# Three groups of set-up loads, row maxima reduced two heads at a time, warm-up products on TensorE and new step orders

## What was changed

- The 22 loads of s_ld0 become three groups with a semaphore each: six for the conditioning, five (and the small copy of cond_a) for layer 0, and ten for later (masks, position table, biases), which are now issued behind the weights of layer 1.
- ScalarE's tables from the masks, and its split of the first weights, move to later places in the set-up.
- The two copies of the identity ahead of elimination A become products of the identity with itself, and that for C moves behind the start of A.
- In layers 1 and 2 one reduction takes the maxima of two heads when their PSUM banks adjoin; all eight banks are one tensor now. The maxima are written where the transposes read them, and the negation goes: the row of ones in the key operand becomes minus one.
- `busy(n, bank)` issues n products of a bf16 identity with a 128 x 512 table, whose result is overwritten: 10 behind the set-up's weights, and those of the table FILL (its numbers add up to 35) inside the layers.
- The scaling ahead of the second norm's transposes becomes a product with a broadcast operand.
- ORDER is new for TensorE, VectorE, ScalarE and GpSimd.

```diff
@@ -44,43 +44,41 @@
 
 ORDER = {
     "tensor": """
-        1.0:xT 1.1:xT 1.0:q 1.0:k 1.1:q 1.1:k 1.1:v 1.0:smax:0-9 1.0:v 1.0:smax:10-15 1.0:probs:0-3 1.1:smax:0-1 1.0:probs:4-5
...
+        1.0:xT 1.1:xT 1.0:q 1.0:k 1.0:v 1.1:v 1.1:q 1.1:k 1.0:smax:0-15 1.0:probs:0-1 1.1:smax:0-1 1.0:probs:2-3 1.1:smax:2-3
+        1.0:probs:4-5 1.1:smax:4-5 1.0:probs:6-9 1.1:smax:6-9 1.0:pv:0-1 1.0:probs:10-11 1.1:smax:10-11 1.0:probs:12-13
...
@@ -88,6 +86,11 @@
 
 
 
+
+FILL = {
+    (1, 'probs', 2, 0): 1, (1, 'probs', 6, 0): 1, (1, 'q', 0, 0): 4, (1, 'smax', 0, 1): 2, (1, 'smax', 4, 0): 5, (1, 'smax', 12, 0):
+    8, (1, 'xT', 0, 0): 2, (2, 'probs', 4, 0): 1, (3, 'pv', 2, 1): 2, (3, 'smax', 0, 0): 1, (3, 'smax', 4, 1): 1, (3, 'smax', 12,
+    1): 1, (3, 'smax', 14, 1): 2, (3, 'wo', 0, 1): 4}
 
 ONCE = ("top", "shares")
 FI = 0.3 * 0.7
@@ -137,6 +140,12 @@
 
     def bank(self, *use):
         return self.banks[self.index[use] % len(self.banks)]
+
+    def adjoin(self, use, other):
+        return self.index[other] % len(self.banks) == self.index[use] % len(self.banks) + 1
+
+    def first_bank(self, *use):
+        return self.index[use] % len(self.banks)
@@ -189,7 +198,8 @@
         def sem(name):
             return ctx.enter_context(nc.semaphore(name))
 
-        banks = [ctx.enter_context(nc.psum_tensor(f"bank{i}", [P, 512], F32)) for i in range(8)]
+        psum = ctx.enter_context(nc.psum_tensor("psum", [P, 8, 512], F32))
+        banks = [psum[:, i, :] for i in range(8)]
 
         work = sb("work", [P, PBUF * TC * S])
         probs = work[:, :].rearrange("p (h t s) -> p h t s", h=PBUF, t=TC)
@@ -236,9 +246,8 @@
 
                 self.in_hi, self.in_lo = (own(f"in_{part}", [P, DC, S], F32R) for part in PARTS)
                 self.on, self.y = own("on", [P, DC, TB, DC, HD]), own("y", [P, TC, D])
-                self.rowmax = own("rowmax", [P, DC, LANES, HL * TC])
-                self.negs = [own(f"negs{u}", [P, HW], F32R) for u in range(DC)]
-                self.nm = [own(f"nm{u}", [HW, P], F32R) for u in range(DC)]
+                self.tops = [own(f"tops{u}", [P, HW], F32R) for u in range(DC)]
+                self.tops_t = [own(f"tops_t{u}", [HW, P], F32R) for u in range(DC)]
                 self.rz = own("rz", [P, DC, DC, TB])
                 self.stat, self.statb = own("stat", [P, 3, TC]), own("statb", [P, 3, TC])
                 self.masked = self.c1t[:, :, :].bitcast(BF16).rearrange("p a (t s) -> p a t s", t=TC)
@@ -426,10 +435,10 @@
             return ins[name].rearrange("(a d) -> a d", a=1).to_broadcast([n, ins[name].shape[0]])
 
         loads_first = [(raw, "raw"), (ident, "ident"), (below, "below")]
-        loads0 = [(raw_t, "raw_t"), (raw_t2, "raw_t2"), (cond_a, "cond_a"),
-                  (cond_w, "cond_w"), (we1, "we1"), (we2, "we2"), (be2, "be2"), (ln_gb, "ln_gb"), (pe_t, "pe_t"),
-                  (w_basis, "w_basis"), (w_outb, "w_outb"), (rank, "cond_64t"), (mask_q, "mask_q"), (mask_k, "mask_k"),
-                  (bqk, "bqk"), (w_mod[0:CA, :], "w_mod"), (rms_rows, "rms"), (w_c2, "w_c2"), (bv_rows, "bv"), (bout_rows, "bout"), (bc2_rows, "bc2")]
+        loads_cond = [(cond_a, "cond_a"), (cond_w, "cond_w"), (we1, "we1"), (ln_gb, "ln_gb"), (we2, "we2"), (be2, "be2")]
+        loads_low = [(raw_t, "raw_t"), (raw_t2, "raw_t2"), (rank, "cond_64t"), (w_basis, "w_basis"), (w_outb, "w_outb")]
+        loads0 = [(pe_t, "pe_t"), (mask_q, "mask_q"), (mask_k, "mask_k"), (bqk, "bqk"), (w_mod[0:CA, :], "w_mod"), (rms_rows, "rms"),
+                  (w_c2, "w_c2"), (bv_rows, "bv"), (bout_rows, "bout"), (bc2_rows, "bc2")]
         loads1 = [(w_out1, "w_out1"), (w_down, "w_down"), (w_out2, "w_out2")]
         s_plain, s_w_out3 = sem("s_plain"), sem("s_w_out3")
         s_staged = {name: sem(f"s_{name}") for name in ("w_in", "w_gate", "w_hid")}
@@ -552,19 +561,19 @@
                 mark[name, "signed"] = note(dve.scalar_tensor_tensor(signed[name][:], part, twice[name][:], part, ALU.mult, ALU.subtract))
 
             dve.wait_ge(s_first, 16 * len(loads_first))
-            note(dve.tensor_copy(gj["C"][:, HC:C], ident[0:HC, 0:HC]))
-            link(dve.tensor_copy(gj["A"][:, HC:C], ident[0:HC, 0:HC]))
+            link(dve.tensor_tensor(gj["A"][:, HC:C], ident[0:HC, 0:HC], ident[0:HC, 0:HC], ALU.mult))
             dve.wait_ge(s_gram, 1)
             link(dve.scalar_tensor_tensor(gj["A"][:, 0:HC], ident[0:HC, 0:HC], 1e-4, banks[7][0:HC, 0:HC], ALU.mult, ALU.add))
             note(dve.tensor_copy(cross[:], banks[7][0:HC, HC:C]))
             note(dve.scalar_tensor_tensor(start_c[:], ident[0:HC, 0:HC], 1e-4, banks[7][0:HC, C:C + HC], ALU.mult, ALU.add))
+            note(dve.tensor_tensor(gj["C"][:, HC:C], ident[0:HC, 0:HC], ident[0:HC, 0:HC], ALU.mult))
             eliminate("A")
             turn_inverse("A", inv_a_t)
             pivots_out("A")
             link(dve.reciprocal(inv_pivots[:], pivots["A"][:]))
             dve.wait_ge(s_low_out, low_out["y"])
             mark["y_over"] = note(dve.tensor_scalar(y_over[:], y[:], inv_pivots[:], None, ALU.mult))
-            dve.wait_ge(s_ld0, 16 * (len(loads0) + 1))
+            dve.wait_ge(s_ld_low, 16 * (len(loads_low) + 1))
             sign("A")
             dve.wait_ge(s_low, low["schur"])
             link(dve.scalar_tensor_tensor(gj["C"][:, 0:HC], banks[3][0:HC, 0:HC], -1.0, start_c[:], ALU.mult, ALU.add))
@@ -650,34 +659,37 @@
                         dve.transpose(of.coh[:, :, :].rearrange("p j w -> p (j w)"), of.ez).then_inc(coh_ok.of(b), 1)
                     if what == "smax":
 
+                        if n == 1 and k == 0:
+                            dve.wait_ge(s_memset, CLEARS)
+                        first = TC * (k % HALF // LANES)
+                        tops = of.tops[k // HALF][:, 0:HALF * TC].rearrange("p (g m) -> p g m", g=LANES)[:, :, first:first + TC]
+                        use, other = (n, b, f"s{k}"), (n, b, f"s{k ^ 1}")
                         if n == 3:
 
                             dve.wait_ge(*L.rowmax.at(b, max(k - 1, 0)))
-                        bank = middle.wait_filled(dve, n, b, f"s{k}")
-                        first = TC * (k % HALF // LANES)
-                        tops = of.rowmax[:, k // HALF, k % LANES, first:first + TC]
-                        if n == 3:
-
+                            bank = middle.wait_filled(dve, *use)
                             dve.memset(of.tick[:, k % 2:k % 2 + 1], 0.0)
 
                             for t in range(TC):
                                 a = dve.tensor_tensor_reduce(of.masked[:, k % 2, t, :], bank[:, t * S:(t + 1) * S], big_q[:, t, :], 1.0, 2 * BIG,
-                                                             ALU.add, ALU.max, tops[:, t:t + 1])
-                        else:
-                            a = dve.tensor_reduce(tops.rearrange("p (t a) -> p t a", a=1), bank[:, :].rearrange("p (t s) -> p t s", t=TC), AX, ALU.max)
-                        a.then_inc(L.rowmax.of(b), 1)
-                    if what == "neg":
-
-                        top = of.rowmax[:, k, :, :].rearrange("p g m -> p (g m)")
+                                                             ALU.add, ALU.max, tops[:, k % LANES, t:t + 1])
+                            a.then_inc(L.rowmax.of(b), 1)
+                        elif k % LANES == 0 and middle.adjoin(use, other):
+
+                            middle.wait_filled(dve, *other)
+                            at = middle.first_bank(*use)
+                            dve.tensor_reduce(tops.rearrange("p g (t a) -> p g t a", a=1), psum[:, at:at + LANES, :].rearrange("p g (t s) -> p g t s", t=TC), AX, ALU.max)\
+                                .then_inc(L.rowmax.of(b), LANES)
+                        elif k % LANES == 0 or not middle.adjoin(other, use):
+                            bank = middle.wait_filled(dve, *use)
+                            dve.tensor_reduce(tops[:, k % LANES, :].rearrange("p (t a) -> p t a", a=1), bank[:, :].rearrange("p (t s) -> p t s", t=TC), AX, ALU.max)\
+                                .then_inc(L.rowmax.of(b), 1)
+                    if what == "turn":
+
                         dve.wait_ge(*L.rowmax.at(b, HALF * (k + 1)))
-                        if n == 1 and b == 0 and k == 0:
-                            dve.wait_ge(s_memset, CLEARS)
-
-                        dve.tensor_scalar(of.negs[k][:, 0:HALF * TC], top, -1.0, None, ALU.mult).then_inc(L.negs.of(b), 1)
-                        dve.wait_ge(*L.negs.at(b, k + 1))
                         for w in range(QUADS):
                             part = slice(HW * w, HW * (w + 1))
-                            dve.transpose(of.nm[k][:, part].bitcast(F32), of.negs[k][part].bitcast(F32)).then_inc(L.nm.of(b), 1)
+                            dve.transpose(of.tops_t[k][:, part].bitcast(F32), of.tops[k][part].bitcast(F32)).then_inc(L.tops_t.of(b), 1)
                     if what == "pv" and k % 2 == 1:
 
                         u = k // 2
@@ -717,7 +729,7 @@
 
```

(100 more changed lines are left out.)

40 lines of the change are left out of this document (8 added, 32 removed).

## The computation

```python
# layer 0, low rank and conditioned: needs an orthogonalized 64 x 64 matrix
chol = cholesky(raw.T @ raw + 1e-4 * eye, lower=True); q = raw @ inv(chol).T
x0 = (((x @ basis.T) * c64) @ (q * signs) * rank) @ out_basis      # added to x
# layers 1, 2, 3: attention with 16 heads of 16 dimensions, over 256 positions
attn = einsum('blhd,bmhd->bhlm', q, k) / 4;  p = softmax(attn, -1)  # layer 3: masked
o = einsum('bhlm,bmhd->blhd', p, v) @ Wo.T
# layer 1 ends with x + (silu(y @ gate.T) * (y @ hid.T)) @ out.T, FF = 1024
# layer 2 adds a field from (relu(cond @ Wc1 ...)) and a coherence gate; layer 3 an RMS norm and a modulation
```

## Where the time went without the edit

| what | value |
|---|---|
| time, median of 3 runs | 266.5 us (265.15 to 267.31) |
| the profiled execution's own time | 267.77 us |
| its span on the slowest core (core 0) | 265.6 us; all cores 257.0 to 265.6 us |
| mean granted TensorE clock, core 0 | 0.912 |
| busy: TensorE (PE), VectorE (DVE), ScalarE (ACT), GpSimd (POOL) | 79%, 71%, 45%, 23% of the span |
| chain of waits that ended last, by engine | PE 49%, DVE 26%, ACT 8%, issue 6%, POOL 5%, DMA 4% |

### Profiler output for the unedited kernel

One profiled execution on the slowest core, in us unless ns is written; L12 is line 12 of the kernel. 1 busy time (PEld: TensorE's weight loads), 2 busy tenths in 40 slices (PEclk: granted clock), 3 DMA queues, 4 the chain that ended last, 5 costly groups with the idle time before them and its releaser, 6 DMA issues.

```text
span 265.6 us, 4734 instructions; the slowest of 8 cores (257.0 to 265.6 us)
## 1 busy us (share of the span) xinstructions
PE 210.7 (79%) x1519; PEld 150.9 (57%) x1519; DVE 189.5 (71%) x887; ACT 118.7 (45%) x259; POOL 62.0 (23%) x86
## 2 busy tenths in 40 slices
PE   0006979966695889879999999999989888898880
PEld 0006444524394765547999988785867566444450
DVE  2999639996459997941836569936983699989154
ACT  1000747542632172676414321575466314938931
POOL 8700020003200000030090000041390311746513
PEclk9999999996589555997999999999998999979998
DMA  2859962000037200000000230046005106000002
GB/s 62 179 85 284 305 275 83 0 1 1 1 140 263 75 1 4 0 2 2 0 2 0 106 133 2 2 164 234 0 1 198 45 2 238 2 4 2 2 0 79
DMA packets 10622, 19.81 MB, mean 75 GB/s; under 512 B 1952, under 2 KB 4196, under 8 KB 10086
## 3 DMA queue, kind: packets, MB, share of 16 engines
q1 hardware_dynamic: 10598, 19.51, 22.7%
HBM read 9.45 MB, written 0.52 MB: 38 GB/s over the span
## 4 chain that ended last, share of the span: by engine, by line
PE 49%; DVE 26%; ACT 8%; issue 6%; POOL 5%; DMA 4%; ACTq 0%; DVEq 0%; POOLq 0%
PE bank L1409 9%; DVE rowmax L667 8%; PE bank L1369 8%; PE bank L1271 7%; PE bank L1422 5%; DMA cvec<-in_cond_a 4%; ACT work L1115 4%; PE bank L1354 4%; PE bank L1391 3%; PE bank L1337 2%; DVE raw L525 2%; DVE raw L531 2%; DVE work L533 2%; DVE c1t L664 2%; PE bank L1171 2%
## 5 line engine op out<-in xcount | busy, mean ns | idle before, releaser
L1115 ACT ACTIVATE work<-bank 128x512 f32<-128x512 f32 x84 | 44.6, 615 | 16.1 <-PE bank L1354 11.6
L667 DVE TENSOR_REDUCE rowmax<-bank 128x2 f32<-128x512 f32 x64 | 39.5, 676 | 1.1 <-PE bank L1337 1.1
L1369 PE MATMUL bank<-work,vp 128*32 128x256 f32 x384 | 28.2, 432 | 1.6 <-ACT work L1138 1.3
L1337 PE MATMUL bank<-ks,qs 63*128 63x256 f32 x192 | 24.2, 345 | 5.5 <-DVE rowmax L667 1.8
L1354 PE MATMUL bank<-qs,ks 64*128 64x256 f32 x192 | 24.2, 342 | 4.8 <-DVE rowmax L667 2.7
L1354 PEld LDWEIGHTS bank<-qs,ks 64*128 64x128 f32 x192 | 15.8, 203 | 16.5 <-issue 7.1
L1337 PEld LDWEIGHTS bank<-ks,qs 63*128 63x128 f32 x192 | 17.0, 214 | 12.9 <-issue 4.7
L664 DVE CUSTOM_DVE_ANT_0 c1t<-bank,big_q 128x256 bf16<-128x256 f32 x64 | 22.9, 421 | 0.1
L686 DVE STREAM_TRANSPOSE raw<-bank 128x512 f32<-128x512 f32 x12 | 8.6, 714 | 18.9 <-PE bank L1369 18.9
L1369 PEld LDWEIGHTS bank<-work,vp 128*32 128x32 f32 x384 | 12.0, 119 | 11.6 <-issue 4.2
L891 POOL TENSOR_TENSOR work<-work,big_k 128x512 f32<-128x512 f32 x12 | 13.6, 1160 | 19.7 <-ACT work L1113 19.7
(11 more groups left out here) (250 smaller groups left out, 495.6 us busy)
## 6 DMA issues: line engine op xcount, KB each, us to landing
qs<-parts SPq DMA_DIRECT2D x18, 256.0 KB, 2.5
ks<-parts SPq DMA_DIRECT2D x18, 256.0 KB, 2.6
staged_in<-in_w_in SPq DMA_DIRECT2D x2, 768.0 KB, 8.5
parts<-in_w_gate SPq DMA_DIRECT2D x1, 1024.0 KB, 13.9
parts<-in_w_hid SPq DMA_DIRECT2D x1, 1024.0 KB, 15.8
w_down<-in_w_down SPq DMA_DIRECT2D x1, 1024.0 KB, 14.8
staged_in<-in_w_in SPq DMA_DIRECT2D x1, 1024.0 KB, 5.5
w_out<-in_w_out SPq DMA_DIRECT2D x3, 256.0 KB, 13.8
```

The costliest lines, as they stand in the source:

```text
L667: a = dve.tensor_reduce(tops.rearrange("p (t a) -> p t a", a=1), bank[:, :].rearrange("p (t s) -> p t s", t=TC), AX, ALU.max)
L1115: act.activation(tile, scores, ACT.Exp, scale=HD ** -0.5).then_inc(L.probs.of(b), 1)
L1337: m = pe.matmul(bank[h][:, t * S:(t + 1) * S], of.qs[at, column, t * P:(t + 1) * P], of.ks[at, column, :], start=True, stop=True)
L1369: m = pe.matmul(pv_bank[HW * i:HW * (i + 1), (k % 2) * S:(k % 2 + 1) * S], of.vp[:, c, DC * (j % HALF) + j // HALF, :], probs_tile(n, b, j ...
```

## Expected

The set-up was taken as bound by two eliminations run one after the other on VectorE. The sum was 266.5 - 8 - 3 - 1 - 3 - 3 + 1 = 249.5 us, predicted as 249 us with a range of 243 to 257 us.

## Timing with the edit

Slower: a run takes 3.6% more time than it did.

| | before | after |
|---|---|---|
| time, median (lowest to highest) | 265.9 us (265.15 to 267.31, 4 runs) | 275.9 us (272.26 to 276.91, 4 runs) |
| ratio of after to before (the medians alone give 1.038) | | 1.036, 95% interval 1.031 to 1.041 |
| slowest core of the profiled execution | 265.6 us | 275.1 us |
| the other cores of it | 257.0 to 263.4 us | 265.9 to 269.9 us |

The changed kernel itself was not measured again beside the experiments; where they are set against it, its first four executions are meant.

The account below looks back on a forecast made before the run.

Parts of the forecast that it names:

- no gain of their own: New step orders of TensorE, VectorE, ScalarE and GpSimd: taken to bring no gain of their own, with no cost booked.
- VectorE's wait between its two eliminations: Set-up: VectorE's 6.80 us idle between the eliminations should nearly vanish through split load counters and an earlier weight load, 6 us.
- two copies of 1.3 us: Set-up, ahead of the first elimination: one becomes a cheap product and one leaves the path, 2 us more.
- the 8 us booked: Set-up: 6 us from the wait and 2 us from the copies; second elimination ends near 54 instead of 62 us.
- should just fit: Set-up: preparation on TensorE and ScalarE, done at 57 us before, moves up with the second elimination and should just fit.
- 3 us in the first 12 us: Serial products and transposes of the first 12 us: 3 us gained as warm-up products fill TensorE's gaps.
- 1 us in the maxima: Stage of the row maxima: 1 us gained from TensorE's clock through the warm-up products.
- 3 us from 100 to 140 us: From 100 to 140 us, where TensorE is busy 36.67 of 40 us: 3 us gained from its clock.
- 1 us of cost: All 45 warm-up products take 17.2 us, but nearly all where TensorE waits, so 1 us is charged.
- the 6 us booked: Warm-up products, net: gains of 3, 1 and 3 us on TensorE less 1 us charged for them.
- 32 pairs and 2 to 3 us: VectorE: 32 paired reductions save a start each, 2 to 3 us; with negations' 3.9 us, about half on path, 3 us.
- The rival named: All warm-up products fall on TensorE's path and bring no clock: 275.7 us; chance of slower by over 1%: 0.03.

## Looking back

### Why the prediction was wrong

**The main cause.** The new step orders lose about 12 us per core, and the prediction took them "as no gain of their own", so as free. With the orders of before and all the rest of the change, a core whose set-up kept its clock took 254.6 us, against 266.6 us with the new orders; the slowest core took 262.5 us in the one execution with a mean clock over 0.92 on every core, against 275.9 us with the new orders and 265.9 us before any change (267.1 us beside that run). The largest single part is one entry: GpSimd's order takes batch 1's second norm ahead of the splitting of layer 2's weights. VectorE's scaling of y then runs beside that splitting and is held until it ends, 4.71 us for an instruction that takes 0.41 us alone; TensorE waits 5.42 us for it and goes on at the half clock. The feed-forward stage took 47.3 us instead of 37.2. With this entry alone put back it took 40.6 us, a core gained 5.7 us, and the kernel took 268.0 us where every core kept a clock over 0.92. The other new orders lose 3.1 us more in this stage and 3.2 us behind it; which entries do so was not traced. The Trainium skill, GPSIMD Engine Reference, section "Key points", says that GpSimd shares its SBUF interfaces with VectorE and that VectorE's instructions with two SBUF inputs contend with it. The trace agrees: products of two SBUF tensors were held (4.71 and 1.50 us), and in the kernel with that entry put back, where the splitting runs earlier, those with one operand in PSUM kept their 0.42 us beside it.

**It is not the new form of the scaling.** With the old form, a product with a per-partition scalar, the long instruction still took 4.58 us on all eight cores, and the stage 46.9 to 47.0 us.

**The stage had no slack to give.** The trace of before showed it: from the y of batch 1 to the end of layer 1 TensorE was busy in 37.20 of 37.20 us, at the full clock. A new order could hardly win there, and could lose. The old order paid for the splitting of layer 2's weights too, as VectorE waited 4.57 us for the norm's statistics behind it, but TensorE had other products in that time. The new order puts the transposes of batch 1 in front of those products.

**The front: right on the chain, wrong on the slowest core.** The forecast was that VectorE's wait between its two eliminations goes, that two copies of 1.3 us ahead of the first go as well, and that the second ends near 54 us. The wait fell from 6.80 to 0.28 us, and the elimination ended at 54.1 to 55.3 us. Of the 8 us booked, the 2 us of the copies were mis-sized: they overlapped and took 1.36 us together, and on the slowest core of after a load that landed 0.8 us later and a wait of 0.49 us for TensorE's product used that up, so the second elimination ended there 6.3 us earlier. And the 8 us were booked as a gain of the time, from the slowest core. On the typical core the elimination ended only 4 us earlier (58.1 to 54.4 us in the middle of the cores), as only the slowest cores of before had waited so long. And on the slowest core of after the gain was given back: TensorE now stands idle 4.5 us ahead of its small products, works at a mean clock of 0.57 from 28 to 60 us, and becomes what ends the set-up; from the elimination to the first norm it took 13.1 instead of 6.8 us. The first norm came at 68.4 us on both slowest cores. That this work on TensorE "should just fit" held at the full clock only. With products put into that wait, none of 16 cores took over 6.8 us for this step, but a typical core became 3 to 4 us slower as a whole; how much time that gives back was not settled.

**The clock: right in direction, too large in size.** The warm-up products were to bring 3 us in the first 12 us, 1 us in the maxima and 3 us from 100 to 140 us, for 1 us of cost. The mean clock from 60 to 100 us rose from between 0.65 and 0.71 on the cores of before to between 0.79 and 0.91 (without the warm-up products it was 0.66 to 0.69). From 100 to 140 us it did not: it was 0.88 to 0.99 before and 0.88 to 0.92 after (0.96 on every core with the orders of before), and the 0.88 that the forecast went by was the lowest of the eight. Without the 45 products the core in the middle took 2.8 us longer, so their net value is about half of the 6 us booked. The stretch from the first norm to batch 1's y is 63.0 us on the slowest core, 64.0 before: from 80 to 100 us VectorE was the busier engine before (18.71 against 14.96 us of 20), and a faster product there ends few waits.

**VectorE's savings: they exist.** A pair of maxima took 1208 ns where two took 1352; 26 pairs save 3.7 us, where the forecast had 32 pairs and 2 to 3 us, and the negations 3.9 us. With the old orders the part of the kernel from the end of layer 1 took 90.0 to 90.8 us, against 91.1 to 92.8 before, so about 1 us reaches the end on most cores and 2 on the slowest; what of that is owed to the warm-up products was not separated.

**The rival named was the wrong one.** The one way to a slower kernel that the prediction named was that all 45 warm-up products fall on TensorE's path and bring no clock, at 275.7 us. That this is nearly the measured 275.9 us is luck: the products gained, and the loss came from the orders.

### What to carry to other kernels

When a change reorders steps on several engines, ask for every long GpSimd instruction which VectorE instructions with all operands in SBUF run beside it now; one that is moved by a single place can stall a stage that was full. Price a new order as a term of its own, above all where TensorE is busy all the time and a wait can only be added. Where the time is that of the slowest core, an earlier start counts only if the engine that takes over the path keeps its clock on every core.

### What the runs showed of the hardware

VectorE's scaling is held until the GpSimd instruction beside it has ended, and not slowed in proportion: 0.41 us became 4.71 us beside a splitting of 4.68 us, and 1.50 us beside a sum of 1.29 us, each ending 0.28 us after GpSimd's. The per-partition scalar form, with one SBUF tensor, was held as well (0.34 us became 4.58 us beside a splitting of 4.54 us).

The same program gets different clocks on the cores of one chip. With the same instructions, TensorE had a mean of 0.57 on one core and 0.88 on another from 28 to 60 us, after an idle stretch of 4.5 and 3.4 us, and the first norm came at 68.4 and 59.6 us. The length of the idle stretch did not decide it: other cores idled 1.7 to 2.1 us and took 13 us for the step ahead of that norm, or 4.0 us and took 5.3. The Trainium skill, TensorE: Matmul & The Clock Gate, section "What's actually happening", says that the gate's rhythm does not start with the kernel, so that the same kernel is measured differently from run to run. The cores of one execution differ here (5.3 to 13.1 us for the same step); that this rhythm is the reason, no run here shows.
